# Routing weights turned in one product of 32 rows, and the work around the stage changes reordered

**Profiler page.** The page is one execution under the profiler, slowest core; times in us unless marked ns, Lnnn a source line. Parts: engine busy times, 40 slices in busy tenths (PEclk is TensorE's granted clock), DMA queues, the critical chain, the costliest instruction groups (busy, mean ns, idle before and its releaser), DMA issues.

```text
span 944.6 us, 14308 instructions
## 1 busy us (share of the span) xinstructions
PE 868.7 (92%) x3982; PEld 465.1 (49%) x3982; DVE 721.7 (76%) x1541; ACT 637.8 (68%) x1153; POOL 589.1 (62%) x560
## 2 busy tenths in 40 slices
PE   7989897787987999999999899999987899999998
PEld 6845463344543444444444456666544444444443
DVE  6956669985676788888865488888886788888874
ACT  3078789977876887788885444444315878788884
POOL 2075775569567766666677355555474766666774
PEclk9999979889999999999999999999989999999999
DMA  8000000000002222211220000000002232123230
GB/s 227 12 1 0 0 1 1 0 1 1 1 1 90 90 91 91 90 55 47 77 91 0 0 2 0 1 1 1 0 1 90 90 93 58 64 89 101 101 102 23
DMA packets 27407, 42.12 MB, mean 45 GB/s; under 512 B 5320, under 2 KB 19036, under 8 KB 27356
## 3 DMA queue, kind: packets, MB, share of 16 engines
q1 hardware_dynamic: 27356, 41.52, 13.8%
HBM read 39.15 MB, written 2.36 MB: 44 GB/s over the span
## 4 chain that ended last, share of the span: by engine, by line
PE 54%; DVE 22%; issue 9%; ACT 8%; POOL 4%; DMA 1%; DVEq 1%; SPq 1%; ACTq 0%; POOLq 0%
PE bank L1780 11%; PE bank L1525 10%; PE bank L1527 9%; PE bank L1526 9%; PE bank L1787 5%; DVE arena L1367 3%; ACT bank L1016 3%; PE bank L1620 2%; POOL rstd L718 1%; PE bank L1747 1%; DVE arena L1414 1%; DVE arena L1413 1%; ACT arena L1008 1%; DVE stats L1199 1%; DVE arena L1441 1%
## 5 line engine op out<-in xcount | busy, mean ns | idle before, releaser
L805 POOL TENSOR_TENSOR arena<-arena 128x512 f16<-128x512 f32 x256 | 293.3, 1159 | 127.0 <-ACT arena L1008 126.2
L1367 DVE TENSOR_TENSOR arena<-bank,arena 128x512 f32<-128x512 f32 x256 | 172.9, 686 | 75.7 <-ACT bank L1016 59.0
L1008 ACT ACTIVATE arena<-arena 128x512 f16<-128x512 f32 x256 | 160.6, 627 | 77.3 <-DVE arena L1367 76.0
L1016 ACT ACTIVATE bank<-bank,eb 128x512 f32<-128x512 f32 x256 | 166.3, 654 | 9.2 <-PE bank L1527 8.7
L1525 PE MATMUL bank<-arena,ew1hi 128*128 128x512 f16 x256 | 97.6, 381 | 1.9 <-DVE arena L1367 1.9
L1526 PE MATMUL bank<-arena,ew1hi 128*128 128x512 f16 x256 | 97.8, 382 | 0.0
L1527 PE MATMUL bank<-arena,ew1lo 128*128 128x512 f16 x256 | 97.7, 382 | 0.0
L1525 PE MATMUL bank<-arena,ew2hi 128*128 128x512 f16 x256 | 97.5, 381 | 0.0
L1526 PE MATMUL bank<-arena,ew2hi 128*128 128x512 f16 x256 | 97.5, 381 | 0.0
L1527 PE MATMUL bank<-arena,ew2lo 128*128 128x512 f16 x256 | 97.5, 381 | 0.0
L830 POOL TENSOR_TENSOR arena<-arena 128x512 f32<-128x512 f32 (+1 forms) x24 | 32.8, 1379 | 86.4 <-DVE arena L1485 65.9
(11 more groups left out here) (278 smaller groups left out, 1850.0 us busy)
## 6 DMA issues: line engine op xcount, KB each, us to landing
arena<-wrows SPq DMA_DIRECT2D x64, 512.0 KB, 5.9
X<-in_L_attn_x_dram SPq DMA_DIRECT2D x8, 256.0 KB, 4.3
out_dram<-X SPq DMA_DIRECT2D x8, 256.0 KB, 5.6
arena<-in_L_ffn_ew_dram SPq DMA_DIRECT2D x2, 512.0 KB, 6.6
arena<-in_L_ffn_ew_dram SPq DMA_DIRECT2D x1, 1024.0 KB
wrows<-arena SPq DMA_DIRECT2D x16, 16.0 KB
arena<-in_L_ffn_gens_dram SPq DMA_DIRECT2D x1, 192.0 KB, 2.6
arena<-in_L_ffn_w_gate_dram SPq DMA_DIRECT2D x1, 192.0 KB, 2.8
```

Source lines behind the costliest of these rows:

```text
L805: pool.tensor_tensor(mo.hlo[:, u % 8, :], mo.hw[:, u % 4, :], mo.hhi[:, u % 8, :], ALU.subtract).then_inc(S.hlo, 1)
L1008: A(mo.hhi[:, u % 8, :], mo.hw[:, u % 4, :], ACT.Copy).then_inc(S.hhi, 1)
L1016: A(bank[MM1_BANK[u]][:, :], bank[MM1_BANK[u]][:, :], ACT.Gelu, scale=1.0 / WS, bias=eb1[:, u:u + 1]).then_inc(S.gelu, 1)
L1367: TT(mo.hw[:, u % 4, :], bank[MM1_BANK[u]][:, :], mo.wB[:, p, u // EB, :], ALU.mult)\
```

**Starting point.**

| what | value |
|---|---|
| time, median of 3 executions | 947.53 us (947.06 to 948.75) |
| profiled execution, its own time | 946.31 us |
| span in the profile | 944.6 us |
| mean granted TensorE clock | 0.973 |
| busy over the span: PE, DVE, ACT, POOL | 868.7, 721.7, 637.8, 589.1 us |
| TensorE busy between 400 and 500 us (experts, stage 4) | 98.90 of 100 us |
| the copy of the 8x512 routing weights (line 1386) | 0.68 us |
| broadcasts of the routing weights (line 615), x64, 512 KB each | 5.9 us from issue to landing (median) |
| start of the first step of stages 4, 5 and 6 | about 281, 511 and 715 us |

**Reference program.**

```python
x = x + 0.5 * ffn0(layernorm(x))                 # stage 1
x = x + token_mixing(layernorm(x))               # stage 2
x = x + 0.5 * ffn0(layernorm(x))                 # stage 3
x = x + 0.5 * experts(layernorm(x))              # stage 4
x = x + flow_attention_causal(layernorm(x))      # stage 5
x = x + 0.5 * experts(layernorm(x))              # stage 6
```

```python
logits = xn @ moe_gate_w + moe_gate_b
topw, topi = jax.lax.top_k(logits, 2)
w_dense = jnp.sum(one_hot(topi, 8) * softmax(topw)[..., None], axis=-2)      # [token, expert]
h = gelu(jnp.einsum('bsd,edh->ebsh', xn, ew1) + eb1)
eo = jnp.einsum('ebsh,ehd->ebsd', h, ew2) + eb2
moe_out = jnp.einsum('ebsd,bse->bsd', eo, w_dense)
```

```python
sink_incoming    = normal / einsum(q + EPS, cumsum(k) + EPS)
source_outgoing  = normal / einsum(k + EPS, cumsum(q) + EPS)
conserved_sink   = einsum(q + EPS, cumsum(k * source_outgoing) + EPS) / normal
conserved_source = einsum(k + EPS, cumsum(q * sink_incoming) + EPS) / normal
cs = exp(conserved_source); source_competition = cs / cumsum(cs) * normal
out = causal_dot_product(q * sink_incoming / normal, k, v * source_competition) * sigmoid(conserved_sink)
```

**Patch.** The routing weights are kept as [expert, block] and turned in a single product of 32 rows (expert and block) by 128 tokens. VectorE copies 32x128 instead of 8x512. SyncE writes the 32 rows to the same scratch and, behind the four broadcasts, fetches the 8x512 form from it; the bias product waits for that. TensorE and ScalarE wait at a stage change for the last product into the banks instead of for the addition to X. In the flow stage the two carry products of the second sum are moved forward, the values of chunk 1 backward with their copy, and the `keep_busy` groups are placed and sized anew. TensorE's wait for the start values of token mixing moves to its first product.

```diff
@@
-        mo.wd = a.take([TILES, E])
+        mo.wde = a.take([E, TILES])
+        mo.wd = mo.wde.rearrange("p e t -> p t e")
+        mo.wrow = a.take([2, P], parts=E * TILES)
+        MO.wback = sem("moe_wback")
@@
-        def stages(eng, ffn0, mixing, experts, flow, ahead):
+        def stages(eng, ffn0, mixing, experts, flow, ahead, products=False):
...
-            eng.wait_ge(FF.x, NCH + CREDIT)
+            if products:
+                eng.wait_ge(FF.down, NCH)
+            else:
+                eng.wait_ge(FF.x, NCH + CREDIT)
             mixing(TM, 0, 2)
...
-            eng.wait_ge(FL.x, NCH)
+            if products:
+                eng.wait_ge(FL.out, NCH)
+            else:
+                eng.wait_ge(FL.x, NCH)
             experts(MO, NCH, 6)
@@
-                sp.dma_start(wrows[c % 2], mo.wT[0:E, c % 2, :]).then_inc(MO.wd, 16)
+                sp.dma_start(wrows[c % 2].rearrange("e (t k) -> (e t) k", k=P), mo.wrow[:, c % 2, :])\
+                    .then_inc(MO.wd, 16)
                 sp.wait_ge(MO.wd, 16 * (c + 1))
                 after(sp, MO.hw, NU * (c - 1))
                 for k in range(E // 2):
                     sp.dma_start(mo.wB[:, c % 2, 2 * k:2 * k + 2, :],
                                  wrows[c % 2, 2 * k:2 * k + 2, :].partition_broadcast(P)).then_inc(MO.wB[k], 16)
+                sp.dma_start(mo.wT[0:E, c % 2, :], wrows[c % 2]).then_inc(MO.wback, 16)
@@
-                        pool.wait_ge(MO.x, NCH + CREDIT)
+                        pool.wait_ge(MO.rT, NCH)
@@
                     if i == 0:
                         gates(a)
-                        value_copy(a)
...
-                    if a < NCH and i != 0:
+                    if a < NCH:
                         value_copy(a)
@@
-            stages(act, ffn0, mixing, experts, flow, ahead)
+            stages(act, ffn0, mixing, experts, flow, ahead, products=True)
@@
-                            dve.tensor_copy(mo.wT[0:E, n, :], bank[7][0:E, :]).then_inc(S.wT, 1)
+                            dve.tensor_copy(mo.wrow[:, n, :], bank[7][0:E * TILES, 0:P]).then_inc(S.wT, 1)
@@
             def mixing(S, first, number):
-                pe.wait_ge(S.init, 1)
-
...
                     if far:
                         o = p * CH
+                        if not lead:
+                            pe.wait_ge(S.init, 1)
@@
                             after(pe, S.dm, c)
+                            pe.wait_ge(S.wback, 16 * c + 16)
                             mm(bank[5][:, :], ebw[:, :], mo.wT[:, cp, :], start=True, stop=False,
                                skip_group_check=True)
@@
                             if mid:
                                 pe.wait_ge(S.wT, i + 1)
+                            elif number == 4:
+                                pe.wait_ge(FF.x, 2 * NCH + CREDIT)
@@
                             if not mid:
-                                keep_busy(9, 0)
+                                keep_busy(9, 2)
                             pe.wait_ge(S.wpair, i + 2)
-                            for t in range(TILES):
-                                last = tr(bank[7][0:E, t * P:(t + 1) * P], mo.wd[:, t, :], ident[:, :])
-                            last.then_inc(S.wpT, 1)
+                            tr(bank[7][0:E * TILES, 0:P], mo.wde.rearrange("p e t -> p (e t)"), ident[:, :])\
+                                .then_inc(S.wpT, 1)
@@
-                def second_sum(b):
+                def second_carry(b):
...
                     for m in range(2):
                         carried(3, m, fl.cum2)
+
+                def second_sum(b):
+
                     pe.wait_ge(S.w2, b + 1)
@@
+                    if i == 0:
+                        second_carry(b)
                     if a < NCH:
                         after(pe, S.pr, a)
                         after(pe, S.snap1, a)
                         turn_chunk(Z, a % 2, S.z, a + 1, S.tr, 1)
                     if i == 0:
-                        keep_busy(2, 5)
                         queries_keys(a)
-                        values(a)
+                    if now and b:
+                        second_carry(b)
                     if now:
                         second_sum(b)
@@
+                    if i == NCH - 1:
+                        keep_busy(4, 1)
                     if now:
                         pe.wait_ge(S.cs, b + 1)
@@
                         last.then_inc(S.ccp, 1)
+                    if i == 0:
+                        values(a)
+                        keep_busy(8, 5)
+                    if i == NCH - 1:
+                        keep_busy(6, 1)
                     if a < NCH and i != 0:
                         first_sum(a)
-                    if i < 0:
-                        keep_busy(7, 5)
                     if 0 <= c:
                         states(c, 3)
                     if now:
-                        if i == NCH - 1:
-                            keep_busy(8, 1)
@@
-            stages(pe, ffn0, mixing, experts, flow, lambda S, first, number: None)
+            stages(pe, ffn0, mixing, experts, flow, lambda S, first, number: None, products=True)
```

More of the change, by code:

```diff
@@ L534, in stages @@
             ahead(TM, 0, 2)
-            eng.wait_ge(FF.x, NCH + CREDIT)
+            if products:
+                eng.wait_ge(FF.down, NCH)
+            else:
+                eng.wait_ge(FF.x, NCH + CREDIT)
             mixing(TM, 0, 2)
             ahead(FF, NCH, 3)
-            eng.wait_ge(TM.x, NCH + CREDIT)
+            if products:
+                eng.wait_ge(TM.out, NCH)
+            else:
+                eng.wait_ge(TM.x, NCH + CREDIT)
             ffn0(FF, NCH, 3)
             ahead(MO, 0, 4)
-            eng.wait_ge(FF.x, 2 * NCH + CREDIT)
+            if products:
+                eng.wait_ge(FF.down, 2 * NCH)
+            else:
+                eng.wait_ge(FF.x, 2 * NCH + CREDIT)
             eng.wait_ge(S0.flo, NU // TILES + 1)
@@ L545, in stages @@
             ahead(FL, 0, 5)
-            eng.wait_ge(MO.x, NCH + CREDIT)
+            if products:
+                eng.wait_ge(MO.rT, NCH)
+            else:
+                eng.wait_ge(MO.x, NCH + CREDIT)
             flow(FL, 0, 5)
             ahead(MO, NCH, 6)
-            eng.wait_ge(FL.x, NCH)
+            if products:
+                eng.wait_ge(FL.out, NCH)
+            else:
+                eng.wait_ge(FL.x, NCH)
             experts(MO, NCH, 6)
```

**Estimate beforehand.** The prediction took TensorE to set the pace in the expert stages, busy 98.90 of 100 us. Its terms, 4 + 2.8 + 0.5 + 1.5 + 1.4 - 1 = 9.2 us saved, gave 938.3 us, range 933 to 943.5.

**Outcome.** The edit saved 1.1% of the run time.

The changed kernel takes 937.31 us (median of 4 executions, 934.65 to 939.16); the kernel before took 947.6 us beside it (947.06 to 948.75). The ratio is 0.989, 95% interval 0.9867 to 0.9912: 10.3 us faster. The execution that the profile shows is the longest of the four (939.16 us, span 937.1 us), so the two traces differ by 7.5 us of span, not by 10.3.

A forecast was written before the change was run, and what follows sets the result against it.

The forecast's parts named there:

- the steady expert chunks: Expert stages: one turn of 32 rows instead of four saves 0.33 us in each of 14 chunks, counted as 4 us.
- stage changes: Five stage changes: TensorE and ScalarE no longer wait for the last addition to X; 0.3 us each, 1.5 us gained.
- TensorE sets the pace: Expert stages, 400 to 500 us: TensorE, busy 98.90 of 100 us, was claimed to pay for the turns in line.
- Start of flow attention: Carry products and values leave the row before the second sum, so VectorE's row products come 2.8 us earlier.
- the shifted busy matmuls: End of flow attention: moving the busy matmuls should save about 0.5 us through the clock.
- Heads of the expert stages: Two expert stage heads: 1.4 us gained from turns and copy, against 1 us lost to the fetched-back form.
- the fetched form would come late in the heads: Expert stage heads: the form lands about 730.9, its product ran at 729.88; about 1 us each, half hidden.
- The feared way to slower: TensorE waits about 0.6 us for the fetched-back form, 16 times, and later flow values delay: 950 us; slower 0.04.

**Why the prediction was right in its sum and not in its steps.**

938.3 us was predicted, 937.31 us was measured. The total is right, but in part by luck. One term, the steady expert chunks, had the right size for the wrong reason. Of the others, gains that were not forecast, for the most part of the clock, offset a loss where a gain was forecast and stage changes that gave half of theirs.

**The main cause of the result.** Two parts carry it. The new way of the routing weights alone (turned in one product of 32 rows, copied as 32x128, bias form fetched back) brought the time to 940.65 us (ratio 0.9928); within it the copy on VectorE, 0.27 us in place of 0.67, gives the steady expert chunks their 0.40 us each. The new order and busy matmuls at the start of flow attention alone brought it to 940.54 us (0.9949). Together that is 1.23%, against 1.10% measured for the whole change; with only the busy matmuls at the end of flow attention put back as they were, the changed kernel took 935.84 us (1.26%).

**Steady expert chunks: 4 us forecast, 4.05 us found over ten intervals, by another mechanism.** The prediction said that TensorE sets the pace there, since it is busy 98.90 of 100 us, and that the gain is the 0.33 us of turns it no longer makes. That step failed. With three more turns added to the changed kernel the distance of two additions to X stayed at 26.26 us and the time at 937.69 us. With TensorE's single turn but VectorE's copy lengthened from 0.27 to 0.67 us the distance went back to 26.66 us, that of before, and the time to 941.83 us. The gain is the shorter copy on VectorE, which stands in line between the multiplications by the routing weights. TensorE waits for it anyway: its weight load behind the copy stood 7.2 us in 12 chunks before and 7.5 us in 14 after. The forecast named the copy only as something that would not keep the gain from TensorE. The sizes were near each other, 0.33 and 0.40 us, which hid the error. What is shown is slack in front of the copy; behind it TensorE may well set the pace, and no run tried that.

The busy time misled: matmuls overlap, 0.38 us busy each at a distance of 0.22 us, so a wait of 0.5 us per chunk hardly shows in it. The Trainium skill says so (Perfetto Trace Analysis, the note at the top of the page): matmul busy time is a bad measure of closeness to the limit, because matmuls are pipelined. This case's trace agrees, with 98.90% of busy time beside a wait in each chunk that 0.33 us of additional work fitted into.

**Start of flow attention: 2.8 us forecast for the order; 2.61 us found for it, and 5.78 us in all.** The forecast was that the row products on VectorE start earlier once the carry products and the values leave the row in front of them. That step was right: at full clock they start 19.77 us behind the last addition of stage 4 with the old order and 17.16 us with the new one. TensorE's wait of 3.23 us for the scaled queries fell to 0.4 us. What the forecast left out here is the clock. In the kernel before TensorE ran at 1.2 GHz in two stretches, from 511.2 us and from 538.5 us, the second behind the wait of 3.23 us; in the changed kernel the whole start ran at 2.4 GHz. The row products start 21.18 us behind the last addition in the kernel before, so the first stretch cost 1.41 us; another 1.03 us were lost behind them, where the second stretch lay. The kernel with the old order and only the routing weights changed had lost the first stretch too, so it is not shown that the new order took that one away. The remaining 0.73 us are the stage change, below.

**End of flow attention: 0.5 us of gain forecast, 1.3 to 2.6 us of loss found.** The step "the shifted busy matmuls should save about 0.5 us through the clock", for which no row was given, had the wrong sign. Moved forward, they left TensorE idle for 3.43 us before the products that sum the states of the last chunks, and the clock fell to 1.2 GHz from 691.3 to 698.0 us, just when these ran. With the old placing TensorE waited 1.07 us there, the half-clock stretch (from 683.4 us) fell on busy matmuls, and the seventh addition came 27.49 us behind the sixth in place of 30.18. In two other kernels with the new placing the idle time was the same 3.4 us, the half-clock stretch half as long, and the seventh addition 29.15 and 28.88 us behind the sixth. VectorE's two small statistics instructions of 1.98 us each, beside GpSimd's products of 1.95 us, lengthen the wait with either placing.

**Stage changes: 1.5 us forecast for five, about 0.7 us found,** all at the start of flow attention. There the row products on VectorE start 16.43 or 16.44 us behind the last addition in the four kernels with the relaxed waits and 17.16 us in the two that have the new order without them; no run tried these waits alone. Elsewhere they bring nothing that shows: in stage 4 the first copy of routing weights comes 6.76 us behind the last addition with them and 6.77 us without, and from the last addition of stage 1 to that of stage 3 it took 171.50 us with them and 171.42 us without. The forecast had said itself that VectorE still has its addition and its statistics to do.

**Heads of the expert stages: 0.4 us net forecast, 2.45 us found, all in stage 4.** There the five kernels with the new way of the routing weights took 58.39 to 59.27 us and the three with the old way 60.39 to 60.84 us. Only those three had a half-clock stretch near 306 us; why is open. The one with the new way but a long copy took 59.24 us, so 1.15 us or more of the difference are not the copy, and 0.3 to 0.85 us are. The turns that were forecast for the heads are real there: with three more turns the first copy came 0.34 us later. In stage 6 nothing was left in the changed kernel (60.20 us, before 60.21). The fetched form is not shown to be the reason: the product waited 2.04 us for it, but with the routing weights' way alone it waited 4.19 us and the head took 59.56 us. What differs is the write of the scratch. The first broadcast followed it by 3.17 us in the changed kernel, by 1.46 us before and by 1.40 us in the kernel with 59.56 us. No run changed this alone, so it is a likely cause and not a shown one; such a late write came up in some executions only. That the fetched form would come late in the heads was forecast, at 1 us each; waits of 0 to 4.19 us were measured, mostly off the path. The feared way to slower, TensorE standing at it in every chunk, did not come: no trace has such a wait outside the heads.

**The start of the kernel** took 2.20 us more in the profiled execution, and no part of the change explains it. The first addition to X came at 67.77 us in place of 64.88, behind a half-clock stretch from about 59.5 to 63 us that the kernel before did not have. The kernel with only the routing weights changed, whose code is that of before there, had such a stretch too and its first addition at 67.91 us; the changed kernel with the longer copy had neither.

**What to carry to other kernels.**

An engine that is busy 99% of a stage need not set its pace at every point: ask which instruction each engine waits for once per round, and test by adding the saved work back. An addition that costs nothing shows more than a removal that gains something, because the removal usually takes away two things at once. When busy matmuls are moved, look at what runs behind the place they leave: here it was 3.43 us of idle time and then real products at half clock. Before a difference of two traces is put down to the change, look whether a kernel without that part of the change shows it too: here two differences did, 1.41 us at the start of flow attention and 2.20 us at the start of the kernel.

**What the hardware showed.**

- The copy's time went by columns, not by partitions: 8x512 took 0.669 us, 32x512 took 0.668 us, 32x128 took 0.269 us. Spreading the same 4,096 numbers over four times as many partitions saved 0.40 us.
- A VectorE instruction on 24 columns (the mean's, line 1240 after, 1221 before) took 1.98 us in the changed kernel and 0.19 us in the kernel before. It began within 0.02 us of a GpSimd product of 1.95 us and ended with it. The Trainium skill (SBUF — State Buffer, SBUF: two separate sides) describes a pair of ports that VectorE and GpSimd hold exclusively, each for a whole instruction, where VectorE's has two SBUF inputs and GpSimd's reads SBUF; the trace agrees, with 1.98 us beside 1.95 us.
- Executions of one and the same kernel spread by up to 6 us here (943.95 to 949.9 us for the kernel before), and the profiled ones differ in how many stretches at half clock they have and where.
- The write of the routing weights to the scratch (16 KB) let the first broadcast go 1.38 to 1.41 us after its issue as 32 rows, but 2.35 to 3.58 us after it in 7 of the 80 cases in five traces. As 8 rows it was 1.45 to 1.48 us in all 48 cases in three traces.
